# One-hot tables of seven items made by one two-tensor comparison in a graph kernel

## The diff under test

GpSimd makes no tables. VectorE makes the seven `pick_s` tables of a group with one comparison of two tensors: the seven values `src_low`, repeated for every column, against a constant table `col_g` that holds each column's number seven times. The table is stored column by column, the seven items side by side, so that a matmul reads its 128 stationary columns with a step of seven elements. `src_low` is stored as float16.

```diff
-POOLED = (1, 3, 5)
...
-        pick_s = at(o, "pick_s", [P, 2, IG, P], F16)
+        pick_s = at(o, "pick_s", [P, 2, P, IG], F16)
...
+        col_g = at(o, "col_g", [P, P, IG], F16)
...
+        src_low = at(o, "src_low", [P, IPAD], F16)
...
+            pool.iota(col_g[:, :, :], [[1, P], [0, IG]], base=0, channel_multiplier=0, **f32).then_inc(consts, 1)
...
-            def onehot_group(i, h):
-                for k in POOLED:
-                    ins = pool.tensor_scalar(pick_s[:, h, k, :], col_h[:, 0:P], src_low[:, i + k:i + k + 1], None, ALU.is_equal)
-                ins.then_inc(onehots_p, 1)
...
-            pool.wait_ge(cols_read, 2)
-            t = 0
-            for g in range(IGROUPS):
-                if g >= 2:
-                    pool.wait_ge(items_done, (g - 1) * IG)
-                onehot_group(g * IG, g % 2)
-                while t < TILES and CHUNKS + 2 * (4 * t + 2) + 2 <= (g + 1) * IG:
-                    split_x(t)
-                    t += 1
-            for t in range(t, TILES):
+            for t in range(TILES):
                 split_x(t)
...
-                    pe.wait_ge(onehots_p, n * 2 + (h + 1))
                     for k in range(IG):
                         off = pe.snap(reg[k], min_val=0, max_val=(NB - 1) * 512)
-                        pe.matmul(psum[:, ds(off, MC)], pick_s[:, h, k, :], pick_m[:, h, k, :], start=False, stop=False,
+                        pe.matmul(psum[:, ds(off, MC)], pick_s[:, h, :, k], pick_m[:, h, k, :], start=False, stop=False,
                                   skip_group_check=True).then_inc(items_done, 1)
...
             def onehot_group(i, h):
+
+                v.tensor_tensor(pick_s[:, h, :, :],
+                                src_low[:, ds(i, IG)].rearrange("p (a k) -> p a k", a=1).to_broadcast([P, P, IG]),
+                                col_g[:, :, :], ALU.is_equal)
                 for k in range(IG):
-                    if k not in POOLED:
-                        v.tensor_scalar(pick_s[:, h, k, :], col_h[:, 0:P], src_low[:, ds(i + k, 1)], None, ALU.is_equal)
                     ins = v.tensor_scalar(pick_m[:, h, k, :], col_h[:, :], key[:, ds(i + k, 1)], None, ALU.is_equal)
                 ins.then_inc(onehots, 1)
 
+            v.wait_ge(consts, 19)
             v.wait_ge(cols_read, 2)
```

More of the change, by code:

```diff
@@ L147, in gnn_moe_kernel @@
         o += MC * 2
+        col_g = at(o, "col_g", [P, P, IG], F16)
+        o += P * IG * 2
         ones_h = at(o, "ones_h", [P, 2], F16)
@@ L152, in gnn_moe_kernel @@
         o += IPAD * 4
-        key_part, key, src_low = (at(o + k * IPAD * 4, n, [P, IPAD]) for k, n in enumerate(("key_part", "key", "src_low")))
-        o += 3 * IPAD * 4
+        key_part, key = (at(o + k * IPAD * 4, n, [P, IPAD]) for k, n in enumerate(("key_part", "key")))
+        o += 2 * IPAD * 4
+        src_low = at(o, "src_low", [P, IPAD], F16)
+        o += IPAD * 2 + 16
         assert IPAD * 4 % 32 == 0 and o <= XPO
@@ L240, in gnn_moe_kernel @@
             S("spans_made"), S("cols_made"), S("cols_read"), S("counted"), S("tables_made"))
-        onehots, onehots_p, items_done, bank_free, evac = S("onehots"), S("onehots_p"), S("items_done"), S("bank_free"), S("evac")
+        onehots, items_done, bank_free, evac = S("onehots"), S("items_done"), S("bank_free"), S("evac")
         strip_put = [S(f"strip_put{s}") for s in range(STRIPS)]
```

## What the kernel has to compute

```python
def _gin_agg(h, src, dst, eps, n_nodes):
    agg = jax.ops.segment_sum(h[src], dst, num_segments=n_nodes)
    return (1.0 + eps) * h + agg
...
h = _gin_agg(x, src, dst, eps1, n)
h = jax.nn.relu(h @ W1a + b1a)
h = jax.nn.relu(h @ W1b + b1b)
h = _gin_agg(h, src, dst, eps2, n)
h = jax.nn.relu(h @ W2a + b2a)
out = h @ W2b + b2b
...
x = x + _L0_gnn_ref(_layernorm(x, axis=-1), edge_index, ...)
x = x + _L0_ffn_ref(_layernorm(x, axis=-1)[None], ...)[0]
```

## Where the time went without the edit

| What | Value |
|---|---|
| Median of three runs | 1364.2 us (1362.98 to 1364.54) |
| The profiled execution: own time, span | 1362.99 us, 1361.2 us |
| First table operation of VectorE, last matmul of the stage (start) | 34.08 us, 301.0 us |
| Stretch 100 to 140 us: busy of PE, DVE, ACT, POOL; clock | 23.52, 36.21, 28.76, 29.88 us; 0.84 |
| Stretch 220 to 260 us: the same | 26.48, 37.89, 25.47, 31.95 us; 0.63 |
| ScalarE: one eviction of a pair of banks, one clearing, x100 each | 824 ns, 828 ns |
| ScalarE beside it: one normalisation, one rounding of x | 597 ns, 400 ns |
| Seven matmuls in a row, seen in the timeline | 1.35 to 2.53 us |
| TensorE's weight load for an item, mean | 117 ns |

### One profiled run, no edit

The page is one execution under the profiler, slowest core; times in us unless marked ns, Lnnn a source line. Parts: engine busy times, 40 slices in busy tenths (PEclk is TensorE's granted clock), DMA queues, the critical chain, the costliest instruction groups (busy, mean ns, idle before and its releaser), DMA issues.

```text
span 1361.2 us, 19750 instructions
## 1 busy us (share of the span) xinstructions
PE 1143.2 (84%) x5370; PEld 831.1 (61%) x5371; DVE 519.3 (38%) x1995; ACT 353.2 (26%) x669; POOL 335.5 (25%) x439
## 2 busy tenths in 40 slices
PE   3665666655999999999999999999999729999980
PEld 0222222224666656556587888888888729999970
DVE  7998999961110101010102222223121344444434
ACT  1677676650111111111110000000000004444430
POOL 2677777870000000000004020202102032222220
PEclk9878786677999999999999999999999959999995
DMA  7233424246523424342186342424332472222218
GB/s 208 97 133 156 193 109 181 97 203 233 191 80 114 155 78 140 108 146 94 58 321 234 107 156 95 169 79 146 132 132 71 138 236 67 70 70 74 73 49 281
DMA packets 77296, 186.09 MB, mean 137 GB/s; under 512 B 11934, under 2 KB 50791, under 8 KB 75585
## 3 DMA queue, kind: packets, MB, share of 16 engines
q1 hardware_dynamic: 69842, 166.16, 34.7%
q0 software_dynamic: 6960, 19.31, 4.1%
q10 hardware_dynamic: 447, 0.00, 0.0%
HBM read 120.80 MB, written 64.64 MB: 136 GB/s over the span
## 4 chain that ended last, share of the span: by engine, by line
PE 75%; DVE 9%; issue 4%; DMA 4%; ACT 2%; POOL 2%; DVEq 1%; SPq 1%; POOLq 0%; ACTq 0%
PE psum L701 33%; PE psum L838 7%; PE psum L849 7%; PE psum L730 6%; PE psum L720 6%; PE psum L683 5%; DVE pick_m L968 4%; PE psum L767 3%; PE psum L712 3%; DVE pick_s L967 2%; PE psum L704 1%; DMA ring<-a_d 1%; ACT strip L553 1%; SPq L412 1%; POOL pick_s L455 1%
## 5 line engine op out<-in xcount | busy, mean ns | idle before, releaser
L701 PE MATMUL psum<-ring,gp 128*128 128x512 f32 (+1 forms) x1400 | 324.1, 382 | 2.3 <-DVE diag_lo L993 1.8
L701 PEld LDWEIGHTS psum<-ring,gp 128*128 128x128 f32 x1400 | 247.1, 188 | 49.6 <-issue 2.7
L683 PE MATMUL psum<-pick_m,pick_s 128*128 128x400 f16 x616 | 168.7, 434 | 109.0 <-DVE pick_m L968 63.5
L455 POOL TENSOR_SCALAR pick_s<-col_h,src_low 128x128 f16<-128x128 f16 x264 | 186.8, 721 | 89.0 <-PE psum L683 69.9
L968 DVE TENSOR_SCALAR pick_m<-col_h,key 128x400 f16<-128x400 f16 x616 | 199.5, 357 | 0.0
L683 PEld LDWEIGHTS psum<-pick_m,pick_s 128*128 128x128 f16 x616 | 72.3, 117 | 205.2 <-issue 186.9
L701 PE MATMUL psum<-ring,xp 128*128 128x512 f32 (+1 forms) x700 | 174.0, 397 | 19.9 <-DVE diag_lo L993 19.9
L701 PEld LDWEIGHTS psum<-ring,xp 128*128 128x128 f32 x700 | 125.5, 190 | 53.6 <-issue 30.8
L496 POOL DMA_INDIRECT rows_d<-rows,slot_i x50 | 49.6, 993 | 306.5 <-DVE slot_i L1090 293.1
L990 DVE SCALAR_TENSOR_TENSOR diag_f<-ident,scale,ring 128x128 f32<-128x128 f32 x50 | 25.3, 505 | 221.4 <-DMA ring<-a_d 220.3
L838 PEld LDWEIGHTS psum<-xbT,w_now 128*128 128x128 f32 x864 | 106.4, 194 | 4.9 <-ACT xbT L619 2.2
(11 more groups left out here) (176 smaller groups left out, 943.3 us busy)
## 6 DMA issues: line engine op xcount, KB each, us to landing
ring<-a_d SPq DMA_DIRECT2D x60, 1280.0 KB, 5.6
a_d<-strip SPq DMA_DIRECT2D x12, 3200.0 KB, 9.1
we<-in_L_ffn_W_dram SPq DMA_DIRECT2D x2, 4096.0 KB, 21.3
xb<-rows_d SPq DMA_DIRECT2D x54, 129.0 KB, 2.1
g_d<-g_st POOLq DMA_DIRECT2D x11, 512.0 KB, 3.6
ys<-y_d SPq DMA_DIRECT2D x8, 640.0 KB, 9.0
ring<-a_d SPq DMA_DIRECT2D x10, 320.0 KB, 3.2
xp_f<-in_x_dram SPq DMA_DIRECT2D x1, 3072.0 KB
```

What stands on the lines that cost most here:

```text
L455: ins = pool.tensor_scalar(pick_s[:, h, k, :], col_h[:, 0:P], src_low[:, i + k:i + k + 1], None, ALU.is_equal)
L683: pe.matmul(psum[:, ds(off, MC)], pick_s[:, h, k, :], pick_m[:, h, k, :], start=False, stop=False, skip_group_check=True).then_inc(items_d ...
L701: mm = pe.matmul(to[:, 0:w], of, moving, start=(s == 0 and k == 0), stop=last and not mine)
```

## Expected

VectorE's table making was taken to bound the count-matrix stage: 2.24 against 2.80 us per group saves 49 us over 88 groups, of which 38 us were kept, giving 1326 us, range 1306 to 1351.

## Measured

The edit saved 1.6% of the run time.

| | us |
|---|---|
| Before, median of 4 runs | 1364.37 (1362.98 to 1364.54) |
| After, median of 4 runs | 1342.78 (1342.33 to 1343.04) |
| Ratio | 0.9844, 95% interval 0.9827 to 0.9861 |
| After, span of the profiled execution | 1340.6 |

What follows compares the result with a forecast made beforehand.

Steps and rivals of the forecast that it cites:

- TensorE waits mostly for VectorE's tables: Building of the count matrix, 34.1 to 301.0 us: TensorE's largest wait is on pick_m, 63.5 of 109.0 us.
- 0.5 us of VectorE's 2.80 us per group: Count-matrix stage: VectorE's instructions are slowed by 0.5 us per group while GpSimd works on its three tables.
- 0.6 us for the one comparison of 896 elements: VectorE's new comparison per group: 0.6 us taken, between 0.37 us and at worst some 1.0 us.
- each group cost 2.24 us, 49 us less over the stage: VectorE per group: 1.64 + 0.6 = 2.24 us (2.0 to 2.65) against 2.80; 49 us less over 88 groups (13 to 70).
- 38 us of the 49: Part of VectorE's 49 us saving in the count-matrix stage expected to reach the kernel's end: 38 us.
- ScalarE's 190 us of work: Reason why not all the saving reaches the end: ScalarE needs 190 us for evictions, clears and normalisation.
- TensorE at half clock: Reason why not all the saving reaches the end: seven matmuls need 2.5 us whenever TensorE's clock is at half.
- The way in which it could have become slower: Comparison at one element per cycle, weight loads twice 117 ns: group 3.1 us, kernel 1372 us; chance of slower 0.08.

## Afterwards

### Why the kernel became faster, and by less than the sum gave

**The main cause.** VectorE limits the stage that builds the count matrix, and its cost for a group of seven items fell from 2.78 to 2.37 us (distance between group starts, less its idle time), because GpSimd no longer works beside it and the one comparison that took over all seven small tables costs as little as the four that it replaced. Two numbers show it. With three tables per group put back on GpSimd into a place that nobody reads, the kernel took 1361.8 us: 18 to 19 of the 21.6 us were lost, without a single new wait of TensorE or VectorE on GpSimd. And the comparison occupies VectorE for 0.60 us, where four single ones occupied it for 4 x 0.16 = 0.64 us.

**Both halves are needed, and neither alone gains more than 0.3%.** With GpSimd's tables gone but all seven made one by one on VectorE, the kernel took 1369.8 us (ratio 1.004). With the one comparison but GpSimd still at work, 1361.8 us (0.9977). With the one comparison stored item after item, so that its value is read with an innermost step of 0, 1364.3 us (0.9995).

**The prediction said that TensorE waits mostly for VectorE's tables.** Right. Its wait for the large tables fell from 63.5 to 47.6 us, and the stage's last matmul starts 20.7 us earlier; the rest of the kernel moved by 0.1 us in the traces.

**It put 0.5 us of VectorE's 2.80 us per group down to GpSimd working beside it.** Right as a mechanism. Large tables took 357 ns in the mean before, 330 after, 375 with the spare tables on GpSimd and 315 with GpSimd silent. The Trainium skill, "SBUF — State Buffer", section "Who interferes with whom", says that GpSimd and VectorE share a pair of ports which one instruction holds alone, if VectorE's runs in a two-port mode, or has two SBUF inputs while GpSimd's reads SBUF. The traces agree for the single-source large tables: their longest one is 321 ns with GpSimd silent and 867 ns with its subtractions beside them. They don't for the comparison, which has two SBUF inputs: beside GpSimd's one-input tables it took 671 to 693 ns in all 88 groups, no longer than alone. So what was slowed here are the large tables.

**It took 0.6 us for the one comparison of 896 elements.** Right: 0.60 us from start to start, and 2.22 us for an undisturbed group where 2.24 were forecast. The Trainium skill, "VectorE: DVE Perf Modes", section on what auto-detection checks, asks for 16-bit data with a step of one for the faster two-tensor form. The runs agree: 693 ns in the column-by-column order, 1096 ns when one operand has an innermost step of 0 and the other two still have steps of one.

**It let each group cost 2.24 us, 49 us less over the stage.** Here the sum was too large. The undisturbed cost was used for all 88 groups, as if GpSimd did nothing more. But it still splits x, 24 times while tables are made, and a group with a split beside it (27 of them) takes 2.60 us; the others took 2.27 us. The mean was 2.37, so VectorE's cost fell by 0.41 x 87 = 35 us, not 49.

**It kept 38 us of the 49.** The allowance for what does not reach the end, 11 us, was about right in size, but it was taken from too large a sum, and of its two reasons (ScalarE's 190 us of work, TensorE at half clock) the first had no part that could be seen: with shorter clearings ScalarE only waited longer. VectorE's idle time rose by 11.4 us (20.8 to 32.2 us), and the stage began 2.0 us later, since the new constant table of 896 columns takes GpSimd 2.71 us at the start, beside a VectorE operation that now takes 2.43 us in place of 0.36. 35 less 11 less 2 is 22 us; 21.6 us were measured. That this late start comes from the constant was not tried by itself, but six traces have the constant, and they agree: the VectorE operation begins at 6.16 to 6.66 us and always ends 0.21 to 0.22 us after GpSimd's, at 8.59 to 8.62 us. In the two traces without the constant it takes 0.36 us.

**Where the idle time comes from.** With matmuls of half the columns, VectorE's idle time fell from 32 to 21 us and the time to 1334.2 us. In that trace the granted clock was 1.00 all through the stage (0.84 and 0.80 in two long stretches of it in the changed kernel), and seven matmuls never took more than 1.38 us. With clearings on ScalarE of 495 in place of 828 ns nothing moved (idle 33 us, last matmul at 280.4 us). So about a third of it is the time of the matmuls: seven take 1.39 us at the full clock and 2.54 us at half, more than VectorE's 2.22 us for the next tables.

The starts of the groups in the traces show more. In the changed kernel 27 of 87 groups start on TensorE over 0.5 us after their tables and the matmuls before them were done, 33.0 us in all. In 27.2 us of it the last clearing, too, had ended over 0.5 us earlier. VectorE's idle time stands behind them: 28.7 of its 32.2 us come before tables that had to wait for such a late group. And they are largely the same groups whatever was changed: counted from 0, groups 9, 16, 17, 24, 30, 31, 37, 38, 44, 45, 52, 58, 59, 66, 67 and 74 are late in the kernel before, the changed one and all six variants, also where the clock was full throughout. So most of the idle time goes back to something on TensorE's side that is neither the tables nor the clearings and is there at the full clock too; slow matmuls add to it. What it is stays open. It was there before the change too (21 late groups, 25.7 us) and weighs more the less VectorE has to do: with GpSimd's splits moved out of the stage VectorE's cost fell by another 9 us, its idle time rose by 6, and the kernel took 1343.5 us, no less than the change.

**The way in which it could have become slower**, one element per cycle and weight loads that show, did not come about: the strided weight load takes 138 ns against 117, and seven matmuls in a row still ran in 1.39 us, about 0.2 us each (1.35 us was the shortest seven before). The 1372 us given for that case were also added up a little high: 3.1 us for each of 88 groups, against 3.03, is 6 us more than 1364. With contiguous weights and the slow comparison the load was back at 117 ns and the kernel no faster for it.

### What to carry to other kernels

Work handed to GpSimd to relieve VectorE may slow what VectorE does beside it. Here three small tables on GpSimd (0.72 us each) cost VectorE about 0.33 us per group, where making them itself takes 0.48 us (3 x 0.16). Before moving such work back, look for one instruction that does it for several items, with every 16-bit operand in steps of one element; here the layout alone decided between 0.60 and 1.0 us. And for the new cost of the limiting engine take the mean with what still runs beside it, not its best group, and expect part of the saving back as its own idle time.

### What the hardware showed beyond what was expected

- The comparison itself was not slowed by GpSimd's tables. With the spare tables it took 671 to 693 ns in all 88 groups, and the next instruction started 0.59 to 0.61 us after it, though GpSimd was busy for over three quarters of the time; the large tables beside it ranged from 303 to 778 ns:

```profile
L967 DVE TENSOR_TENSOR pick_s<-src_low,col_g x88: 671/678/693, 36.1 to 293.0; 128x896 f16<-128x896 f16 x88
L971 DVE TENSOR_SCALAR pick_m<-col_h,key x616: 303/337/778, 36.7 to 295.3; 128x400 f16<-128x400 f16 x154
```

  Under GpSimd's two-input subtraction it could be: up to 1262 ns in the changed kernel.
- In the trace with matmuls of 200 columns in place of 400, at the same number per group, the full clock (1.00) was granted throughout the stage, with TensorE busy for 40.93 of 80 us in place of 52.01. At the full clock the halving itself brought almost nothing: the matmuls of a group follow each other after 167 ns in place of 176.
- An operation of VectorE can end with one of GpSimd, whenever it began: 0.36 us of work took up to 2.43 us beside the 2.71 us that GpSimd takes to write the 896 columns of the new constant.
- A weight load with a step of seven elements costs about a fifth more (138 against 117 ns), not seven times.
